# GpSimd's low parts in two halves, together with a re-ordering of a fused attention, second attention and expert kernel

## The edit

GpSimd writes its share of each low part of the exponentials in two instructions of half the columns. Sent with that: the order of the small input loads and their queues; the batch-norm vectors ahead of the attention loop; heads kept as high and low halves into the projection, whose weights stand twice, with input and bias added by matmuls of their own; fp32 transposes of the second layer's output instead of two fp16 parts; all eight token comparisons on VectorE; the last expert weights' low part after the dispatch comparisons; biases broadcast by the load instead of by a one-row matmul; the final addition on VectorE instead of in PSUM; and other numbers of fillers. The core of the diff, cut:

```diff
-        W = (8, 6, 0, 0, 4, 3, 2, 1, 3, 4, 2)
+        W = (8, 5, 0, 0, 4, 2, 2, 1, 0, 3, 2)
...
-            for k, v in enumerate((gn_w, gn_b)):
-                sp.dma_start(vecg[k:k + 1, :].rearrange("o (r c) -> o r c", r=2), row(v).unsqueeze(1).to_broadcast([1, 2, C])).then_inc(s["d_vecg"], 16)
+            for k, w in enumerate((qw, kw)):
+                sp.dma_start(wqk_n[k * C:(k + 1) * C, :].rearrange("o (r c) -> o r c", r=2), twice(w, [C, 2, C])).then_inc(s["d_wqk"], 16)
...
-            for k, v in enumerate((qb, kb)):
-                src = v.rearrange("(p h d) -> p h d", p=HP, h=2).unsqueeze(2).to_broadcast([HP, 2, REP, DH])
-                sp.dma_start(vq[k * HP:(k + 1) * HP], src).then_inc(s["d_vec"], 16)
...
-                z = slice(elow(i), CPB * NTOK)
-                g.tensor_tensor(flat(etl, i)[:, z], flat(e32, i)[:, z], flat(eth, i)[:, z], ALU.subtract).then_inc(s["e_lo2"], 1)
+                mid = (elow(i) + CPB * NTOK) // 2
+                for z in (slice(elow(i), mid), slice(mid, CPB * NTOK)):
...
-            def t1_low():
-
-                pool.wait_ge(s["t1_hi"], 1)
-                g.tensor_tensor(t1s[:, chs(0), C:P], t1[:, chs(0), :], t1s[:, chs(0), 0:C], ALU.subtract).then_inc(s["t1_lo"], 1)
...
+            layer1_fold()
+            layer1_scaled()
...
-                if i == 1:
-                    layer1_fold()
-                if i == 2:
-                    layer1_scaled()
...
-            gate_parts()
...
-            pool.wait_ge(s["x2_lo"], 1)
+            pool.wait_ge(s["disp_ok"], 2 * NCH)
             weights_low(3)
-            token_of(6)
-            token_of(7)
...
+            keep_warm(1, 3)
...
-                                pe.wait_ge(s["e_lo2"], i + 1)
+                                pe.wait_ge(s["e_lo2"], 2 * (i + 1))
...
+            def residual(b):
+
+                pe.wait_ge(s["pj_in"], 3)
+                pe.wait_ge(s[("s_max", "e_ok")[b]], (NI - 1, NI)[b])
+                for c in range(CPB):
+                    mm(bank[TB[b]][:, c * C:(c + 1) * C], xp[C:P, b, c * P:(c + 1) * P], ident2[C:P, 0, :], start=(c == 0), stop=False,
+                       skip_group_check=True)
...
+            def residual_T(b):
+
+                pe.wait_ge(s["pj_in"], 3)
+                if b == 0:
+                    pe.wait_ge(s["bn_Bs"], 1)
+                    pe.wait_ge(s["w1_ok"], 1)
+                else:
+                    pe.wait_ge(s["s_max"], NI)
+                mm(bank[XB[b]][:, 0:NTOK], ident2[C:P, :, :].rearrange("p r c -> p (r c)"), xp[C:P, b, :], start=True, stop=False,
+                   skip_group_check=True)
...
             def out_proj(b):
 
-                pe.wait_ge(s["pj_in"], 3)
-                pe.wait_ge(s[("s_max", "e_ok")[b]], NI)
                 pe.wait_ge(s["ot_ok"], b + 1)
                 for c in range(CPB):
-                    last = mm(bank[TB[b]][:, c * C:(c + 1) * C], otx[:, b, c * P:(c + 1) * P], pwi[:, 0, :], start=True, stop=True)
+                    last = mm(bank[TB[b]][:, c * C:(c + 1) * C], ot[:, b, c * P:(c + 1) * P], pwt[:, 0, :], start=False, stop=True,
+                              skip_group_check=True)
                 last.then_inc(s["t0_ok"], 1)
 
             def out_proj_T(b):
-                pe.wait_ge(s["bn_Bs"], 1)
-                pe.wait_ge(s["w1_ok"], 1)
...
             def t1_T(b):
 
-                pe.wait_ge(s[("t1_lo", "t1_lo2")[b]], 1)
-                for c in range(CPB):
-                    last = nc.tensor.transpose(bank[AB[b]][:, 0:P].bitcast(F16)[:, c * P:(c + 1) * P], t1s[:, b * CPB + c, :], ident16[:, :])
+                pe.wait_ge(s["t1_ok"], b + 1)
+                for c in range(CPB):
+                    last = nc.tensor.transpose(bank[AB[b]][0:C, c * P:(c + 1) * P], t1[:, b * CPB + c, :], ident[:, :])
...
             def gate(b):
-                pe.wait_ge(s["g16_ok"], 2)
                 pe.wait_ge(s["t1T_ok"], b + 1)
                 for c in range(CPB):
-                    for k in range(2):
-                        last = mm(bank[AB[b]][:, NTOK + c * NE:NTOK + (c + 1) * NE], t1T[:, b * NTOK + c * P:b * NTOK + (c + 1) * P],
-                                  g16[:, k, :], start=(k == 0), stop=(k == 1))
+                    last = mm(bank[AB[b]][:, NTOK + c * NE:NTOK + (c + 1) * NE], t1T[:, b * NTOK + c * P:b * NTOK + (c + 1) * P],
+                              gwc[0:C, :], start=True, stop=True)
...
-                pe.wait_ge(s["w1e_ok"], 4)
+                pe.wait_ge(s["w1e_ok"], (2, 4)[gr])
...
-            keep_warm(2, 3)
+            layer1_weights()
+            keep_warm(2, 4)
             shift(0)
...
-            keep_warm(2, 1)
+            residual(0)
+            residual_T(0)
             weighted(NI - 3)
-            keep_warm(1, 1)
+            keep_warm(1, 3)
             heads_T(0)
             weighted(NI - 2)
-            keep_warm(1, 1)
+            residual(1)
             out_proj(0)
             weighted(NI - 1)
             out_proj_T(0)
-            keep_warm(2, 1)
+            residual_T(1)
             heads_T(1)
...
-            keep_warm(5, 3)
+            keep_warm(2, 3)
...
-                pe.wait_ge(s[("h_ok", "h_ok2")[b]], (1, EG)[b])
-                for c in range(CPB):
-                    mm(bank[HB[0][b]][0:C, c * P:(c + 1) * P], t1[:, b * CPB + c, :], ident[:, :], start=(c == 0), stop=False,
-                       skip_group_check=True)
-            for b in range(B):
                 pe.wait_ge(s["ynum_ok"], b + 1)
                 for c in range(CPB):
-                    last = mm(bank[HB[0][b]][0:C, c * P:(c + 1) * P], yt[:, b * CPB + c, :], ident[:, :], start=False, stop=True,
-                              skip_group_check=True)
+                    last = nc.tensor.transpose(bank[HB[0][b]][0:C, c * P:(c + 1) * P], yt[:, b * CPB + c, :], ident[:, :])
                 last.then_inc(s["o_T"], 1)
 
...
+            def input_rows():
+
+                act.wait_ge(s["cols2_ok"], 1)
+                a.activation(xp[C:P, :, :], xd[C:P, :].rearrange("p (b n) -> p b n", b=B), ACT.Identity,
+                             bias=cols2[C:P, 0:1]).then_inc(s["pj_in"], 1)
...
-            def t1_high(b):
-                act.wait_ge(s["t1_ok"], b + 1)
-                a.activation(t1s[:, chs(b), 0:C], t1[:, chs(b), :], ACT.Copy).then_inc(s["t1_hi"], 1)
...
+                if step == NI - 1:
+                    e_high(step - 1)
...
+                if step == 4:
+                    input_rows()
...
+            expert_weights(3)
...
-            expert_weights(3)
...
-            def constants():
-
-                dve.wait_ge(s["cols2_ok"], 1)
-                v.tensor_scalar(otx[C:P, :, :], xd[C:P, :].rearrange("p (b n) -> p b n", b=B), cols2[C:P, 0:1], None,
...
-                v.tensor_tensor(hw[:, b, :, :], heads[:, :, 0:2 * DH], rinv[:, b, :].unsqueeze(2).to_broadcast([P, CPB * HEADS, 2 * DH]),
-                                ALU.mult).then_inc(s["hw_ok"], 1)
-                dve.wait_ge(s["hw_ok"], b + 1)
-                v.tensor_reduce(on[:, b, :, :], hw[:, b, :, :].rearrange("p g (k d) -> p g d k", k=2), AX,
-                                ALU.add).then_inc(s["on_ok"], 1)
+                v.tensor_tensor(on[:, b, :, :], heads[:, :, 0:2 * DH], rinv[:, b, :].unsqueeze(2).to_broadcast([P, CPB * HEADS, 2 * DH]),
+                                ALU.mult).then_inc(s["on_ok"], 1)
...
+            layer1_means()
...
-            v.tensor_copy(osb[:, 0, :], bank[HB[0][0]][0:C, 0:NTOK]).then_inc(s["osb_ok"], 1)
+            for b in range(B):
+                dve.wait_ge(s["t1T_ok"], b + 1)
+                dve.wait_ge(s["o_T"], b + 1)
+                v.tensor_tensor(osb[:, b, :], bank[HB[0][b]][0:C, 0:NTOK], t1T[:, img(b)], ALU.add).then_inc(s["osb_ok"], 1)
```

More of the change, by code:

```diff
@@ L84, in build @@
         xd = sb("xd", [P, T])
-        vecs = sb("vecs", [4, P])
-        vecg = sb("vecg", [2, P])
+        vecs = sb("vecs", [6, P])
         vecs2 = sb("vecs2", [6, P])
@@ L90, in build @@
         w1a_n = sb("w1a_n", [P, P])
-        vbrow = sb("vbrow", [1, NCH * C])
+        vbb = sb("vbb", [P, C])
         gb = sb("gb", [P, NE])
-        b2row = sb("b2row", [1, NE * C])
+        b2b = sb("b2b", [CAP, NE * C])
         gw32 = sb("gw32", [C, NE])
@@ L125, in build @@
         w1_16 = sb("w1_16", [P, 2, NE, FH, P], F16)
-        pwi = sb("pwi", [P, 2, C])
+        pwt = sb("pwt", [P, 2, C])
+        ident2 = sb("ident2", [P, 2, C])
         gwc = sb("gwc", [P, NE])
-        g16 = sb("g16", [P, 2, NE], F16)
-        cols = sb("cols", [P, 4])
-        colg = sb("colg", [P, 2])
+        cols = sb("cols", [P, 6])
         cols2 = sb("cols2", [P, 6])
@@ L159, in build @@
         rinv = sb("rinv", [P, B, CPB * HEADS])
-        hw = sb("hw", [P, B, CPB * HEADS, 2 * DH])
-        on = sb("on", [P, B, CPB * HEADS, DH])
-        otx = sb("otx", [P, B, NTOK])
+        on = sb("on", [P, B, CPB * HEADS, 2 * DH])
+        ot = sb("ot", [P, B, NTOK])
```

(112 more changed lines are left out.)

29 lines of the change are left out of this document (5 added, 24 removed).

## The computation

```python
x = conv_attention(x)            # (2, 64, 16, 16): group norm, 4 heads of 16, softmax over 256 tokens, 1x1 conv, + x
t = to_tokens(x)                 # 512 tokens x 64 channels
t = t + offset_attention(ln(t))  # one head; rows by softmax, columns by their sum; batch norm, relu, + its input
t = t + experts(ln(t))           # 8 experts, top 1, 80 slots each, 64 -> 256 -> 64
return from_tokens(t)
```

```python
attn = softmax(einsum('bhdn,bhdm->bhnm', q, k) / 4)          # first attention
out = conv1x1(einsum('bhnm,bhdm->bhdn', attn, v), pw, pb) + x
bn = gamma * (t - bn_mean) * rsqrt(bn_var + 1e-5) + beta     # t = Wt (x - x_r) + bt
logits = h @ gate_w + gate_b; idx = argmax(softmax(logits))  # routing
y = (relu(buf @ w1 + b1) @ w2 + b2)[idx, pos] * prob
```

## The kernel as it stood

| | |
|---|---|
| time, median of 3 runs | 66.23 us (66.15 to 66.47) |
| profiled execution: its time, its span | 66.13 us, 64.3 us |
| TensorE matmul busy | 55.3 us (86%) |
| VectorE, ScalarE, GpSimd busy | 44.9 us (70%), 34.7 us (54%), 26.3 us (41%) |
| chain that ended last, shares of the span | PE 44%, DVE 18%, ACT 10%, POOL 7%, issue 7%, SPq 5%, DMA 3% |
| granted clock, 30 to 44, 44 to 51, 51 to 58 us | 1.00, 0.94, 0.82 |
| GpSimd busy, 16 to 30 us | 8.47 us |
| one low part on GpSimd, 320 columns and 192 columns | 0.79 us, 0.55 us |
| the fillers of `keep_warm` | 55, 18.5 us of TensorE |

### Profiler output for the unedited kernel

The page is one execution under the profiler, slowest core; times in us unless marked ns, Lnnn a source line. Parts: engine busy times, 40 slices in busy tenths (PEclk is TensorE's granted clock), DMA queues, the critical chain, the costliest instruction groups (busy, mean ns, idle before and its releaser), DMA issues.

```text
span 64.3 us, 1438 instructions
## 1 busy us (share of the span) xinstructions
PE 55.3 (86%) x460; PEld 32.8 (51%) x460; DVE 44.9 (70%) x182; ACT 34.7 (54%) x88; POOL 26.3 (41%) x52
## 2 busy tenths in 40 slices
PE   3995999999999899696969699999798499999910
PEld 1334435444655576455544433493243279999700
DVE  4365980749699688889786690789779935995800
ACT  0085252644999866697654364872697066321120
POOL 6994400000043999753892429002802509900000
PEclk9999999999999999999999999999999558999998
DMA  0321100279996000000000000000000000000012
GB/s 0 113 44 49 31 21 1 26 208 199 202 202 166 10 0 0 0 0 5 0 0 10 0 0 0 0 0 0 0 0 0 10 0 0 10 0 10 0 30 52
DMA packets 3612, 2.25 MB, mean 35 GB/s; under 512 B 1163, under 2 KB 3603, under 8 KB 3604
## 3 DMA queue, kind: packets, MB, share of 16 engines
q1 hardware_dynamic: 3308, 2.09, 16.0%
q10 hardware_dynamic: 296, 0.07, 0.5%
HBM read 2.02 MB, written 0.13 MB: 33 GB/s over the span
## 4 chain that ended last, share of the span: by engine, by line
PE 44%; DVE 18%; ACT 10%; POOL 7%; issue 7%; SPq 5%; DMA 3%; DVEq 0%; ACTq 0%; POOLq 0%
PE bank L454 12%; PE bank L751 4%; ACT qkm L913 3%; PE bank L494 3%; PE bank L726 3%; PE bank L767 3%; DMA vecs<-in_L_conv_kb_dram 3%; POOL etl L362 3%; ACT eth L940 2%; SPq L284 2%; PE bank L740 2%; DVE disp L1372 2%; PE bank L873 2%; DVE etl L1188 2%; PE bank L610 2%
## 5 line engine op out<-in xcount | busy, mean ns | idle before, releaser
L454 PE MATMUL bank<-ones_bf 128*128 128x512 bf16 x55 | 18.5, 446 | 1.1 <-DVE ones_bf L1101 1.1
L362 POOL TENSOR_TENSOR etl<-e,eth 128x320 f16<-128x320 f32 (+1 forms) x7 | 5.3, 765 | 13.5 <-ACT eth L940 13.5
L454 PEld LDWEIGHTS bank<-ones_bf 128*128 128x128 bf16 x55 | 5.0, 108 | 7.4 <-issue 4.7
L1177 DVE TENSOR_REDUCE nmax<-bank 128x2 f32<-128x512 f32 x8 | 5.5, 690 | 2.3 <-PE bank L524 2.3
L413 POOL TENSOR_TENSOR w<-w,w 128x512 f16<-128x512 f32 x4 | 4.6, 1157 | 4.3 <-ACT w L1034 4.3
L934 ACT ACTIVATE e<-bank 128x512 f32<-128x512 f32 x8 | 4.8, 606 | 2.8 <-PE bank L547 1.4
L913 ACT ACTIVATE qkm<-bank,mcols,lomask 128x256 f16<-128x256 f32 x8 | 4.1, 564 | 2.0 <-PE bank L494 1.9
L940 ACT ACTIVATE eth<-e 128x512 f16<-128x512 f32 x8 | 5.0, 638 | 0.0
L1188 DVE TENSOR_TENSOR etl<-e,eth 128x192 f16<-128x192 f32 (+2 forms) x8 | 4.3, 552 | 0.3 <-ACT eth L940 0.2
L420 POOL TENSOR_SCALAR comb<-slotrow,slotid 80x512 f16<-80x512 f16 x2 | 3.3, 1640 | 2.4 <-ACT slotrow L1012 2.4
L1167 DVE SCALAR_TENSOR_TENSOR qk<-bank,cols,qkm 128x256 f16<-128x256 f32 x6 | 2.7, 479 | 1.7 <-ACT qkm L913 1.7
(11 more groups left out here) (218 smaller groups left out, 130.0 us busy)
## 6 DMA issues: line engine op xcount, KB each, us to landing
w<-in_L_ffn_w_dram SPq DMA_DIRECT2D x3, 512.0 KB, 7.1
xd<-in_x_dram SPq DMA_DIRECT2D x2, 128.0 KB, 2.8
out_dram<-osb SPq DMA_DIRECT2D x2, 64.0 KB, 2.0
wqk_n<-in_L_conv_qw_dram ACTq DMA_DIRECT2D x1, 32.0 KB, 2.6
wqk_n<-in_L_conv_kw_dram ACTq DMA_DIRECT2D x1, 32.0 KB, 2.4
wvp_n<-in_L_conv_vw_dram SPq DMA_DIRECT2D x1, 32.0 KB, 2.1
w1a_n<-in_L_attn_Wt_dram SPq DMA_DIRECT2D x1, 32.0 KB, 2.0
vecg<-in_L_conv_gn_w_dram SPq DMA_DIRECT2D x1, 0.5 KB
```

What stands on the lines that cost most here:

```text
L362: g.tensor_tensor(flat(etl, i)[:, z], flat(e32, i)[:, z], flat(eth, i)[:, z], ALU.subtract).then_inc(s["e_lo2"], 1)
L454: mm(bank[k][:, :], ones_bf[:, :], ones_bf[:, :].unsqueeze(1).to_broadcast([P, 4, P]), start=True, stop=True, skip_group_check=True)
L1177: v.tensor_reduce(nmax[:, i, :], two(bank[SBANK[i % 2]][:, :]), AX, ALU.max, negate=True).then_inc(s["s_max"], 1)
```

## On the chip

The kernel now needs 4.4% less time.

The changed kernel takes 63.98 us (median of 4, 63.36 to 66.3) against 66.33 us (median of 4, 66.15 to 66.47) for the one before: a ratio of 0.956, 95% interval 0.951 to 0.961. Executions of one kernel fall into groups more than 1% apart, and the ratio compares the faster group of each; on the chips of the experiments the kernel before also ran at 64.2 to 65.0 us, which none of its first four executions did. The profiled execution of the changed kernel took 64.49 us, span 62.8 us, against 66.13 and 64.3.

The account below looks back on a forecast made before the run. No single engine bounds the kernel; chains hopping between engines set the end. Terms 0.6 + 0.6 + 0.5 + 0.5 + 0.8 + 0.5 + 0.2 - 0.3 give 3.4 us, taken as 2.7: 63.5 us, range 61.7 to 65.9.

Parts of the forecast that it names:

- The dispatch: Sending tokens to experts: last weights' low part held until all comparisons are done, 0.8 us off, perhaps 0.5 of slowed matmuls.
- The fillers: Ahead of the second image's transposes: three fillers of 0.82 us go, 0.5 us off.
- The opening: Start of the kernel: late bias vectors issued earlier from the other queue, one filler out, about 0.6 us off.
- Attention and the heads: Attention: batch-norm work ahead of the loop, net 0.6 us off; heads' high-low sum taken over by the projection, 0.5 off.
- The reduction of 0.42 us per image: Heads' sum of high and low on VectorE, taken over by the projection: 0.5 us off with the first image's share.
- The end: Direct fp32 transposes shorten the gate path by 0.2 us; VectorE's two further comparisons and both final additions give back 0.3.
- The sum: Whole kernel: terms add to 3.4 us off, taken as 2.7 since several may uncover other waits.
- The way to the other side: Layer-one stage: fewer fillers halve the clock; with split low parts and residual matmuls, near 67.5 us; slower given 0.13.

## Looking back

### Why the prediction was right or wrong

**The main cause.** The kernel got faster because the stage that sends tokens to experts no longer stalls, with TensorE at its full clock through it in the trace, and because three filler matmuls came off the path ahead of it. Between the slot numbers and the first expert result the traces show 6.81 us before and 5.39 after; the stretch with the fillers went from 6.38 to 5.41. Put alone into the kernel before, these two edits (GpSimd's last weights' low part behind the dispatch comparisons, three fillers out) took it to 62.37 us, ratio 0.966 (0.960 to 0.972), below the 63.4 us of the whole change's faster executions. The rest of the change costs more than it gains, for the most part by one load in the opening: with that load put back as one row the changed kernel took 62.51 us. The step that names the change, halving GpSimd's low parts, is worth nothing that the trace can show: with whole instructions the eight exponentials of attention took 11.92 us against 11.91. The changed kernel's executions at 63.4 us have no trace. A trace of the same kernel with only GpSimd's wait undone, at 63.34 us, has the clock full from 12 to 58 us too, and 5.33 us between the slot numbers and the first expert result.

**The dispatch: right on the stall and its size, too simple on the cure.** The forecast took 0.8 us for the stall and 0.5 us for slowed matmuls; the traces show 1.42 us off. One comparison of VectorE took 1.20 us instead of 0.29 while GpSimd made its subtraction of 1.17 us; after it the granted clock stood at half from about 50.1 to 53.6 us. The Trainium skill, page "SBUF — State Buffer", section "Who interferes with whom", says that the second port pair of VectorE is GpSimd's too and, when a VectorE instruction runs in a two-port mode, is held for a whole instruction, so that the later one blocks; the trace agrees: all eight comparisons take 0.30 us once GpSimd's work lies behind them. What was too simple was to see the wait in the diff as the cure. In the changed kernel, with that wait undone, the subtraction ran at 47.63 us, mostly ahead of the comparisons, and the time was 63.17 us: the earlier copy of its operand on ScalarE had moved it as well.

**The fillers: right, but undersized.** 0.5 us was put down; the stretch lost 0.97. Taking out the three alone shortened the path there by 0.74 us, and the change takes one more filler, of 0.22 us, out of the next four. The mistake was to discount a filler directly ahead of an operand that was already there. That the two gains need each other was not foreseen. In the kernel before, taking out the fillers alone gave 0.6% (within the noise) and the late subtraction alone 0.4%, both together 3.4%. In the traces of the fillers' edit and of the late subtraction the granted clock stood at half for some 7 us, up to 54.8 and 54.6, and from the slot numbers to the first expert result it took 8.10 and 7.42 us, longer than the 6.81 of the kernel before; with both edits it took 5.27 at full clock.

**The opening: wrong side.** The step said that the late bias vectors go earlier and 0.6 us comes off. The first exponential came 1.16 us later. The vectors did come earlier, and the 0.40 us that TensorE had waited for them is gone, but the values' bias, now written to 128 partitions by its load, landed 3.45 us after its issue, and TensorE waited 1.26 us for it at 7.54 us, with five fillers still behind it in its fixed order. With the bias as one row again the changed kernel took 62.51 us (62.36 to 64.28), ratio 0.968. Two groups of matmuls of the gate and batch-norm vectors, moved ahead of the loop, take another 0.47 us there (15.29 to 15.76), a price that the forecast left out. The forecast had read who waited before, and not what each moved or widened load would be waited for. Here the Trainium skill, page "DMA: Bandwidth & Descriptors", section "Why small descriptors are slow (HBM only)", puts a fixed cost on each descriptor; this load has 128 rows of 256 bytes and took 3.45 us to land, where one of 32 KB in the same opening, the first of the attention weights, took 2.5, so that trace alone does not make the row size the reason. The wide load was not alone in being late: the values' weights, issued at 3.80 us, landed after 3.3 us beside it and after 2.4 with the bias as one row.

**Attention and the heads: right sign, too large.** ScalarE's 1.04 us wait for GpSimd did go, but 0.6 us was forecast and the start of the eighth exponential is 11.91 instead of 12.07 us behind that of the first. The step that had held the wait, from the sixth to the seventh exponential, went from 2.15 to 1.61 us; the one ahead of it grew from 1.40 to 1.88, because ScalarE's copy of the input rows (0.72 us at 24.89) now stands in it and the sixth exponential starts right behind, at 25.63. The forecast named this copy but set too little against it. TensorE's wait for VectorE's small subtraction of the maxima, 0.44 us, is no new cost: it was 0.51 before. The reduction of 0.42 us per image also went, 0.5 us in the forecast, but TensorE now adds input and bias by matmuls of its own (0.49 and 0.58 us for the first image) just ahead of the weighted sums; from the eighth exponential to the first scaled projection 6.51 us became 6.33.

**The end.** Forecast: 0.2 off in the gate path, 0.3 given back by VectorE's further comparisons and final additions. The traces show 0.18 given back up to the slot numbers and 0.11 off behind the experts. Small, and the signs were the other way round.

**The sum.** In the profiled pair the span fell by 1.50 us, less than the 2.7 forecast; by the ratio the faster executions fell by 2.9 us, 4.4%. The forecast 63.5 us lies near the 63.4 us of those, and the range of 61.7 to 65.9 held. That is in part luck: the opening, attention and the heads were to bring 1.7 us and cost 0.8, and the agreement in the total is owed to which executions were compared. The profiled pair, 66.13 and 64.49 us, is 2.5% apart, and on a chip where the kernel before also ran at 64.19 to 65.03 us the changed kernel with only GpSimd's wait undone came to a ratio of 0.979 (0.970 to 0.988). In a second trace of nearly the same kernel (span 61.6 us, only GpSimd's wait undone), the first exponential came at 15.74 instead of 16.84 us, with the same instructions ahead of it: TensorE's first fillers take 0.43 us each and later ones 0.21, and the moment of that step differs between executions. The Trainium skill, page "TensorE: Matmul & The Clock Gate", section "What's actually happening", says that the number of matmuls at the lower clock at the start varies between runs of one kernel; the traces agree as far as the rate goes, with the first eight projection matmuls taking 1.92 us in one and 1.10 in another of the same opening. None of the first four executions before was as fast as 64.2 us; others of the same kernel were. What part of the 4.4% that makes is open. The way to the other side that the forecast named, half clock in the layer-one stage for want of fillers and 67.5 us, did not come: the granted clock is 1.00 from 12 to 47 us in every trace.

**Left open.** Why the clock falls at 50, at 47.8 or not at all is not settled. The mean granted clock speaks for the two edits together: 0.961 to 0.972 in the executions of 62.22 to 62.38 us, against 0.942 to 0.945 in those of 64.06 to 64.23 us with either alone. But none of these has a trace, the traces of the single edits ran some 1.3 us ahead of that of both from the opening on, and the changed kernel with the bias as one row had the clock at half from 47.1 to 50.6 us in its trace, though TensorE had been as busy just ahead of it (3.46 of 3.5 us, and 3.43 in the changed kernel).

### What to carry to other kernels

Before a comparison or copy on VectorE that the path needs, look what GpSimd is released to do at that moment, and by which other engine: moving that other engine's work can cure the collision as well as a wait. A filler is worth its clock only where the next operand is late; ahead of a ready one it costs nearly its full length (0.74 of 0.82 us here). Try edits together as well as one by one: here 0.4% and 0.6% alone were 3.4% together. When loads are reordered or widened, price each by its landing time and the first instruction in order behind it, not only the one that was late before.

### What was not expected of the hardware

- TensorE's rate in the opening differs between executions of the same instructions: eight matmuls of 256 columns took 1.92 us or 1.10 us at the same start of 10.13 us, and everything behind them moved by 1.05 us. The granted clock in the profile reads 1.00 there in both; in one trace of the changed kernel's opening it reads half from about 8 to 11.3 us.
- A stretch at half clock may start where TensorE is hardly idle: with the comparisons undisturbed and TensorE busy 3.03 of the 3.5 us before 47.5, it fell to half at 47.8 for 7 us; with busy 3.13 and the three fillers out as well it stayed full from there to 61 us. The second of these traces ran 1.3 us later from the opening on, so the fillers are not all that differs.
